# Routed blocks: the next block's state and products of weights in front of the last down product

### Which function is being tuned?

```python
def step(h, p):
    op = jnp.argmax(h[0, 0, :NOPS])
    q = h @ p['wq'][op]
    k = h @ p['wk'][op]
    v = h @ p['wv'][op]
    attn = jax.nn.softmax(jnp.einsum('bqd,bkd->bqk', q, k) * scale, axis=-1)
    y = jnp.einsum('bqk,bkd->bqd', attn, v) @ p['wo'][op]
    h = jnp.where(p['am'][op], y, h)
    z = jax.nn.relu(h @ p['w1'][op] + p['b1'][op]) @ p['w2'][op] + p['b2'][op]
    h = jnp.where(p['fm'][op], z, h)
    return (h, None)
out, _ = jax.lax.scan(step, x, xs)     # 33 steps; h is 32 x 256 x 32
```

### Which lines change?

TensorE reads the next block's state between the down products of the last two chunks of a feed-forward, not behind the last one. If the next block runs and has an attention, the products of weights are made right there, in bank 5 (before: banks 0 and 1, at the start of the attention). Only the first block still makes its own at its start. The mask reads bank 5, and the second projection, which writes bank 5, now waits for both masks. A block without a feed-forward does the same at its end.

```diff
+                def matrices(q):
+
+                    pe.wait_ge(sets[q]["matrices"], 16)
+                    for i, (a, b) in enumerate(((0, 1), (2, 3))):
+                        mm = pe.matmul(ps[:, 5, i * 128:(i + 1) * 128], m.wsm[q][:, a, :], m.wsm[q][:, b, :],
+                                       start=True, stop=True)
+                    mm.then_inc(sets[q]["mats_ready"], 1)
+
+                def next_matrices():
+
+                    state(pe, "pe", regs, 1 - p)
+                    with pe.If(running(pe, regs)):
+                        with pe.If(pe.snap(regs[2]) > 1):
+                            matrices(1 - p)
+                        with pe.Else():
+                            pe.nop()
+
                 def attention():
-                    pe.wait_ge(sg["matrices"], 16)
-                    for i, (a, b) in enumerate(((0, 1), (2, 3))):
-                        mm = pe.matmul(ps[:, i, 0:128], m.wsm[p][:, a, :], m.wsm[p][:, b, :],
-                                       start=True, stop=True)
-                    mm.then_inc(sg["mats_ready"], 1)
+                    if leading:
+                        matrices(p)
                     pe.wait_ge(sg["mats_masked"], 1)
                     project(0, 4)
+                    pe.wait_ge(sg["mats_masked"], 2)
                     project(1, 5)
                     pe.wait_ge(sg["u_copied"], 1)
-                    pe.wait_ge(sg["mats_masked"], 2)
                     pair_scores(0, 0)
...
                         if k >= 2:
                             pe.wait_ge(sg["z2_copied"], k - 1)
+                        if k == NCH - 1:
+                            next_matrices()
                         wait_relu(pe, sg, 2 * k)
                         wait_relu(pe, sg, 2 * k + 1)
                         for j in range(J):
...
                         mm.then_inc(sg["z2_ready"], 1)
-                    state(pe, "pe", regs, 1 - p)
...
                     pe.sem_inc(sg["z2_copied"], NCH)
-                    state(pe, "pe", regs, 1 - p)
+                    next_matrices()
...
-                    dve.scalar_tensor_tensor(m.sabd[:, :], ps[:, 0, 0:128], float(C) ** -0.5, m.blkone[:, :],
+                    dve.scalar_tensor_tensor(m.sabd[:, :], ps[:, 5, 0:128], float(C) ** -0.5, m.blkone[:, :],
                                              ALU.mult, ALU.mult).then_inc(sg["mats_masked"], 1)
-                    dve.tensor_tensor(m.vobd[:, :], ps[:, 1, 0:128], m.blkone[:, :], ALU.mult).then_inc(sg["mats_masked"], 1)
+                    dve.tensor_tensor(m.vobd[:, :], ps[:, 5, 128:256], m.blkone[:, :], ALU.mult).then_inc(sg["mats_masked"], 1)
```

### What did one profiled run look like?

One profiled execution on the slowest core, in us unless ns is written; L12 is line 12 of the kernel. 1 busy time (PEld: TensorE's weight loads), 2 busy tenths in 40 slices (PEclk: granted clock), 3 DMA queues, 4 the chain that ended last, 5 costly groups with the idle time before them and its releaser, 6 DMA issues. The chain is left out here.

```text
span 625.5 us, 15132 instructions
## 1 busy us (share of the span) xinstructions
PE 538.3 (86%) x6151; PEld 324.8 (52%) x6156; DVE 407.7 (65%) x756; ACT 300.1 (48%) x511; POOL 157.7 (25%) x209
## 2 busy tenths in 40 slices
PE   7966879989999888787888879689998999899983
PEld 3555644659998632264655544326552654265420
DVE  5769886862224698786888858635765575568453
ACT  4157543233221300257888854354655465656562
POOL 1024520000000000404665600001770276038400
PEclk9768999999788889897999999768999999999987
DMA  8400042000000290000000000000000000000002
GB/s 242 44 2 3 4 166 57 2 1 1 1 1 0 45 209 18 2 2 1 3 2 1 3 19 1 9 11 2 2 2 12 1 2 1 12 1 2 1 6 70
DMA packets 21794, 15.05 MB, mean 24 GB/s; under 512 B 17209, under 2 KB 20313, under 8 KB 21082
## 3 DMA queue, kind: packets, MB, share of 16 engines
q1 hardware_dynamic: 21722, 14.00, 9.2%
HBM read 8.71 MB, written 1.08 MB: 16 GB/s over the span
## 5 line engine op out<-in xcount | busy, mean ns | idle before, releaser
L1909 ACT ACTIVATE R<-ps 128x512 f32<-128x512 f32 x96 | 52.1, 594 | 41.3 <-PE ps L1657 41.3
L2085 DVE TENSOR_REDUCE R<-ps 128x4 f32<-128x1024 f32 x48 | 56.5, 1209 | 11.6 <-PE ps L1643 11.3
L1436 POOL TENSOR_TENSOR R<-R 128x512 f32<-128x512 f32 x32 | 45.3, 1417 | 47.5 <-DVE R L1370 47.5
L1993 POOL TENSOR_TENSOR R<-R 128x512 f32<-128x512 f32 x42 | 53.3, 1268 | 15.7 <-ACT R L1909 15.7
L1370 DVE TENSOR_TENSOR R<-ps,lasting 128x512 f32<-128x512 f32 x64 | 41.2, 687 | 13.9 <-PE ps L1302 13.9
L1657 PE MATMUL ps<-tmpA,R 32*128 32x256 f32 x384 | 49.2, 374 | 0.0
L1643 PE MATMUL ps<-R,tmpA 32*128 32x256 f32 x384 | 48.4, 408 | 0.0
L1403 ACT ACTIVATE R<-R 128x1536 f32<-128x1536 f32 x32 | 47.3, 1477 | 0.1
L1302 PE MATMUL ps<-R,Q 32*128 32x128 f32 (+1 forms) x512 | 31.2, 358 | 14.9 <-ACT R L1419 14.9
L1302 PEld LDWEIGHTS ps<-R,Q 32*128 32x128 f32 x512 | 25.3, 192 | 22.5 <-DVE R L1370 19.0
L1657 PEld LDWEIGHTS ps<-tmpA,R 32*128 32x128 f32 x384 | 36.3, 185 | 1.0
(11 more groups left out here) (328 smaller groups left out, 1154.9 us busy)
## 6 DMA issues: line engine op xcount, KB each, us to landing
R<-z SPq DMA_DIRECT2D x16, 256.0 KB, 5.0
R<-in_qv SPq DMA_DIRECT2D x1, 2560.0 KB
x<-in_x SPq DMA_DIRECT2D x4, 256.0 KB, 3.0
out<-x SPq DMA_DIRECT2D x4, 256.0 KB, 2.7
lasting<-in_lasting SPq DMA_DIRECT2D x1, 811.0 KB, 8.7
early<-in_early SPq DMA_DIRECT2D x1, 793.5 KB, 7.3
scatter<-in_scatter SPq DMA_DIRECT2D x1, 512.0 KB, 5.8
P<-scratch_w SPq DMA_DIRECT2D x16, 32.0 KB, 2.4
```

The lines of the kernel that those rows point to most:

```text
L1436: pool.tensor_tensor(diagonal(u), diagonal(u), diagonal(u), ALU.mult).then_inc(diag_squared[1], 1)
L1909: act.activation(m.et[:, g % 2, j, :], ps[:, turned_bank(g, j), :], ACT.Exp)\
L1993: pool.tensor_tensor(m.esum[:, g % 2, two, :], m.et[:, g % 2, two, 0:N], m.et[:, g % 2, two, N:2 * N], ALU.add).then_inc(sg["halves_added" ...
L2085: dve.tensor_reduce(m.parts[:, g % 2, :, a:a + 2, 3 * g].rearrange("p s i -> p i s"), ps[:, a:a + 2, :].rearrange("p i (s m) -> p i s m", ...
```

### What were the times without the change?

| | us |
|---|---|
| median of 3 runs | 633.46 (630.22 to 634.5) |
| the profiled execution | 627.3, span 625.5 |
| TensorE busy in the span | 538.3 (86%) |
| VectorE busy | 407.7 (65%) |
| ScalarE busy | 300.1 (48%) |
| routed blocks: from 399.2 us to the end | 226.3 |

### Did it help?

The edit saved 0.79% of the run time.

The change made the kernel faster by 0.8%: 627.75 us (median of 17 runs, 621.41 to 631.49) against 633.41 us (17 runs, 626.99 to 636.8), ratio 0.9921, 95% interval 0.9895 to 0.9947, or 3.4 to 6.7 us. The two medians lie 5.7 us apart.

The account below looks back on a forecast made before the run. TensorE was taken to bound the boundary between two routed blocks. From 633.5 us, 1.2 us for three boundaries and 1.3 us for the clock gave 631 us; predicted 631.2 us, 8 times in 10 between 627.5 and 635.5.

Parts of the forecast that it names:

- a gain within 1%: Whole kernel: time within 1% of the kernel before, chance 0.89; faster by over 1% 0.06, slower by over 1% 0.05.
- each of three boundaries at 0.4 us: Boundaries into an attention: projection starts 0 to 0.86 us earlier, 0.4 us in the middle, about 1.2 us for three.
- the price of the read and of the branches: TensorE's sequencer, between the last two down products: 1.95 us from a down product's start to the products of weights.
- up to 0.89 us of branches: Behind the last down product: remaining branches take 0 to 0.89 us, so the projection starts between 482.66 and 483.55 us.
- three equal boundaries: Ends of feed-forwards that lead into an attention: three, each counted with the same gain, about 1.2 us together.
- The clock: TensorE behind the first two boundaries: with less idle time, half the cost of two falls is saved, 1.3 us.
- its two stretches of 3 us (0.61 and 0.54): Clock behind the first two boundaries into an attention: falls for 3 us, costing about 1.2 and 1.4 us.
- The weights: Load of the weights: asked for at 475.80 us, landing takes 2.3 us, so TensorE isn't held up.
- the boundary without an attention: In the strongest way to a slower kernel, this boundary and the end lose about 1 us each, some 639 us in all.

### Why the change gained more than the prediction said

The 627.75 us measured lie just inside the range of 627.5 to 635.5 us, at its lower end, and the forecast of a gain within 1% held. That is in part luck: the prediction put each of three boundaries at 0.4 us, of which two gave over four times as much and one nothing.

**The main cause.** TensorE no longer stands still between the last down product and the next attention. A *boundary* here is the stretch from the start of the third of a feed-forward's four down products to the first projection of the next block's attention; three of them lead into an attention, the first one from the code ahead of the loop into the loop. At the second and third the kernel before took 4.59 and 4.66 us, the kernel after 2.85 and 2.63 us, with the products of weights, the last down product and the projection back to back. That is 1.74 + 2.03 us of the 5.3 us by which the routed blocks became shorter between the two traces; second traces of both kernels give 1.64 and 1.87 us of 5.4 us. About half of it is the read of the state: moved alone, without the products, it shortened all three boundaries to 3.66 to 3.70 us. The other half is the products and the mask: they now run while the last down product would wait for VectorE's relu (0.48 us) or is streaming.

**Whether the products' move pays on the whole time is not shown.** With the read alone moved the kernel took 624.0 us (4 runs), 0.9869 of the kernel before (0.9809 to 0.9929); the change as a whole took 0.9921 (0.9895 to 0.9947), and the intervals overlap. Next to the read alone the products gave 0.8 and 1.1 us at the second and third boundary and lost 1.0 us at the first, and the trace of the change has two falls of the clock that the trace of the read alone lacks.

**Where the prediction failed: the price of the read and of the branches.** It charged 1.95 us from the start of a down product to the products of weights wherever they stand, and let up to 0.89 us of branches follow the last one, for 0.4 us gained at each boundary. That 1.95 us was the way from the last down product through read, branches and the jump into the attention. Split over two places, either part was hidden: the products start 1.00 us behind the start of the third down product, as soon as it ends, and at the second and third boundary the projection starts as the last one ends. With the read alone moved, the last down product kept its place, 1.55 us behind the one before, and the wait of 0.9 us was gone. TensorE's sequencer thus works through the read and the branches while multiplications that it has already handed on still run. The Trainium skill has the two parts of this in "Advanced Engine Details and Errata", Sequencer Loop: instructions for the engine are pushed into a queue, and control instructions are executed in the sequencer's microcode. The trace agrees: at the second boundary no wait stands between the products at 487.74 us and the projection at 489.60 us.

**The first boundary gave nothing, which the prediction did not see.** It counted three equal boundaries. At the first the kernel after waits 1.99 us in front of the projection (1.89 us in its second trace), and the boundary takes 4.69 us, as long as before (4.65 us). The wait hangs on code that TensorE jumps over. With the added code removed from two paths that never run, the wait is gone and the boundary takes 2.62 us; with nine multiplications added on such a path to the kernel before, its wait of 0.94 us ahead of the products becomes 3.52 us (one execution), while the other two boundaries stay at 4.55 us. I read it as a load of code, which no trace shows directly. In the trace of the kernel after, one packet of an instruction queue (0.02 MB) moves within half a microsecond around 428 us, while the last down product runs, and the projection starts 2.8 us later:

```profile
DMA packets 1, 0.02 MB, mean 33 GB/s; under 512 B 0, under 2 KB 0, under 8 KB 0
...
q8 instruction: 1, 0.02, 14.9%
```

These are DMA rows of the window from 427.9 to 428.4 us (packets and MB; then queue, kind, packets, MB, share of the engines). They don't name the engine whose code it is, and the packet alone proves nothing: with the code taken out one of the same size moves at this boundary too, between 431.2 and 431.6 us, again while the last down product runs (from 431.30 us), and there is no wait. So this reading rests on the runs with code added and removed. They don't separate the length of the jump from where its target lies among the pages of code, for both edits shift the code behind them as well. The Trainium skill gives a rule in "Runtime: NRT & Kernel Launch", Instruction fetch mechanics: code is fetched ahead in blocks of 16 KiB, and a taken branch to a target outside the current two pages waits until the target's page is fetched. The size of the packet and the part that untaken code plays agree with it; how many pages TensorE has at hand no run here shows. The price here was 1.9 to 2.6 us of added wait (1.99, 1.89 and 3.52 - 0.94 us).

**The clock: right in kind.** A *fall* is a drop of TensorE's granted clock from 1.00 to 0.50. The prediction counted half of two falls, 1.3 us, at 1.2 and 1.4 us each. Both pairs of traces show one fall fewer, 1.5 us: a fall makes the way from the first to the third projection 4.5 to 4.7 us instead of 3.0 us, so it costs 1.5 to 1.7 us. The prediction had it lower because its two stretches of 3 us (0.61 and 0.54) lie only in part in the fall: from 423 to 426 us the clock was 0.50. Over the eight traces of this study, of eight boundaries into an attention with 1.7 to 1.8 us of idle time in three pieces, five had a fall behind them; of thirteen with at most 0.9 us none; of three with a wait of 1.9 us or more in one piece all three. Filling the idle time with multiplications that nobody reads kept the clock up behind all three boundaries. The Trainium skill, "TensorE: Matmul & The Clock Gate", Part 1, has the same two levels of the clock, released by activity, and the rows of 0.50 and 1.00 agree. That filling alone makes the whole kernel faster isn't shown: 0.9977, interval 0.9938 to 1.0017.

**The sum.** Forecast 1.2 us of boundaries and 1.3 us of clock, 2.5 us; found 3.8 us and about 1.5 us. The boundaries were sized at a third of what they gave, although one of the three gave nothing; that is the term the prediction had wrong. The weights landed 2.4 us after their issue and held nothing up, as forecast; the boundary without an attention stayed as it was (4.26 us before, 4.25 us after, from the third down product to the next block's first multiplication, with 1.64 us of idle time in front of it in both).

**What stays open.** How much of the measured 3.4 to 6.7 us is the clock's in the mean of many runs: falls come and go between executions of one kernel (behind the first and second boundary in one trace of the kernel before, behind the first and third in the other). In the one trace with the idle time filled and nothing moved, the routed blocks took 215.2 us against 218.7 and 217.9 us before, so falls can be worth about 3 us there; its median over 10 runs was only 1.6 us lower, with an interval that holds zero. And why the run with the read alone moved has no fall in the last feed-forward, where both traces of the kernel after and both of the kernel before have one (10.6 to 10.8 us instead of 8.0 us) after the same 1.64 us of idle time: it was traced once.

### What carries over to other kernels?

Put register reads and branches behind multiplications that are already handed on and in front of a wait that is there anyway: here a gap of 0.9 us marked "issue" was gone at no cost to the work around it, though the same read and branches are still executed. Look at the code that a jump passes over too: here instructions that never ran cost 2 us at one jump, as much as the change gained at another. Try the cheap part of a change by itself: the read alone did no worse here than the whole. And after closing a gap look at the clock behind it, not only at the gap.

### What did the runs show of the hardware that was not expected?

Nine multiplications on a path that is never taken lengthened one wait of TensorE from 0.94 to 3.52 us (one execution). Falls of TensorE's clock to its lower level (rows of 0.50 and 0.52, where 1.00 is the upper) followed pieces of idle time of 0.48, 0.9 and 0.38 us within one boundary of 4.6 us in five of eight cases, though no piece was longer than 0.95 us; a fall cost 1.5 to 1.7 us.
